# Row maxima subtracted in 256-column matmuls, and stored magnitudes of silu, in a one-core decoder layer

## What was changed

In self-attention VectorE now multiplies the transposed maxima by a per-partition 0/-1 column and writes them four times over (128 x 512) from PSUM to SBUF; ScalarE's 128 x 128 copy is gone. The subtraction then takes 8 matmuls of 256 columns with a stationary tile of ones, in place of 32 of 64 columns. In the up stage ScalarE stores, beside the rounded silu, its magnitude from the same input, and SyncE writes it to a new DRAM tensor; the order of two stores is swapped. The product-maximum stage reads the magnitudes in place of silu into six slots of its own and ScalarE no longer takes them there; the silu of blocks 0 and 1, which the down stage finds in SBUF, comes by two extra loads of 1.5 MB.

```diff
@@ -129,8 +129,8 @@
         beta_b, ones_v = sb("beta_b", [P, H]), sb("ones_v", [P, H])
         tri = sb("tri", [P, P], BF16)
         causal = sb("causal", [P, S], BF16)
-        top, top_t = sb("top", [P, HG, HW]), sb("top_t", [P, P])
-        lane, pick = sb("lane", [P, K]), sb("pick", [P, K, S])
+        top, top_t = sb("top", [P, HG, HW]), sb("top_t", [P, K, P])
+        lane, minus, ones = sb("lane", [P, K]), sb("minus", [P, K]), sb("ones", [P, S])
         p_t = sb("p_t", [P, 2, HG, K * S])
         a_rec = sb("a_rec", [P, H])
         att = sb("att", [P, 2, D])
@@ -319,12 +319,11 @@
                             rows = slice(h * HW, (h + 1) * HW)
                             nc.tensor.matmul(score[(1 - g) * S:(2 - g) * S, h, (K + f) * S:(K + f + 1) * S], k_t[u][rows, f, cols], q_t[u][rows, f, cols],
                                              start=(f == 0), stop=False, skip_group_check=True)
-                for f in range(K):
-                    for g in range(2):
-                        for h in range(HG):
-                            rows = slice(h * HW, (h + 1) * HW)
-                            mm = nc.tensor.matmul(score[(1 - g) * S:(2 - g) * S, h, (K + f) * S:(K + f + 1) * S], pick[rows, f, :],
-                                                  top_t[rows, g * S:(g + 1) * S], start=False, stop=(f == K - 1), skip_group_check=True)
+                for g in range(2):
+                    for h in range(HG):
+                        rows = slice(h * HW, (h + 1) * HW)
+                        mm = nc.tensor.matmul(score[(1 - g) * S:(2 - g) * S, h, K * S:2 * K * S], ones[rows, :],
+                                              top_t[rows, :, g * S:(g + 1) * S], start=False, stop=True, skip_group_check=True)
                 mm.then_inc(s["flipped"], 1)
 
             def attend(n, c, u, t):
@@ -434,11 +433,6 @@
                     wait(act, s["feat_done"], n * 2 - 1 + j)
                     nc.scalar.activation(f_exp[:, j, :, :], src[:, :, t * P:(t + 1) * P], ACT.Exp).then_inc(s["f_exped"], 1)
 
-            def top_out(n):
-                act.wait_ge(s["top_turned"], n + 1)
-                wait(act, s["flipped"], n)
-                nc.scalar.activation(top_t[:, :], score[:, 0, K * S:K * S + P], ACT.Copy).then_inc(s["top_moved"], 1)
-
             def exp(n):
 
                 act.wait_ge(s["flipped"], n + 1)
@@ -481,7 +475,6 @@
                         feat_exp(n + 1, b, u, t + 1)
                     elif not last:
                         feat_exp(n + 1, b + 1, 1 - u, 0)
-                    top_out(n)
                     if not (first and t == 0):
                         o_high(n - 1, 6 * t % 2)
                     item(PER * t)
@@ -579,7 +573,7 @@
             nc.vector.tensor_copy(causal[S:P, :], tri[S:P, S:P]).then_inc(s["consts_done"], 1)
             nc.vector.tensor_reduce(lane[:, :], ident[:, :].rearrange("p (h w) -> p w h", h=HG)[:, 0:K, :], AX, ALU.max).then_inc(s["consts_done"], 1)
             dve.wait_ge(s["consts_done"], 11)
-            nc.vector.tensor_scalar(pick[:, :, :], lane[:, :].unsqueeze(2).broadcast_to([P, K, S]), -1.0, None, ALU.mult).then_inc(s["consts_done"], 1)
+            nc.vector.tensor_scalar(minus[:, :], lane[:, :], -1.0, None, ALU.mult).then_inc(s["consts_done"], 1)
             dve.wait_ge(s["consts_done"], CONSTS_DVE)
 
             def features(n, u, t, r):
@@ -617,6 +611,13 @@
                 rows = slice(S, P) if g == 0 else slice(0, S)
                 nc.vector.tensor_tensor(delta[rows, :, 0:HW], v_n[u][rows, t, :, 0:HW], m_out[rows, g, :, :], ALU.subtract).then_inc(s["delta_done"], 1)
 
+            def spread(n):
+
+                dve.wait_ge(s["top_turned"], n + 1)
+                wait(dve, s["flipped"], n)
+                nc.vector.tensor_tensor(top_t[:, :, :], score[:, 0, K * S:K * S + P].unsqueeze(1).broadcast_to([P, K, P]),
+                                        minus[:, :].unsqueeze(2).broadcast_to([P, K, P]), ALU.mult).then_inc(s["top_moved"], 1)
+
             def update(n, g):
 
                 dve.wait_ge(s["mem_written"], n * 2 + g + 1)
@@ -667,6 +668,7 @@
                     n = b * 4 + t
                     r = t % 2
                     recall(n, 0, u, t)
+                    spread(n)
                     if not (first and t == 0):
                         o_low(n - 1, 0)
                     update(n, 0)
@@ -1463,6 +1468,8 @@
             def store_h(i):
                 sp.wait_ge(h_rounded, i + 1)
                 sp.dma_start(group(silu, i), flat(h_int, i)).then_inc(h_stored[i % 2], 16)
+                sp.wait_ge(abs_done, i + 1)
+                sp.dma_start(group(silu_abs, i), flat(h_abs, i)).then_inc(a_stored[i % 2], 16)
 
             def store_u(i):
                 sp.wait_ge(topped, 4 * i + 4)
@@ -1489,15 +1496,16 @@
                     load_x(i // NG + 2)
                 if i >= 1 and i + 1 < N:
                     load_g(i + 1)
+                if i >= 1:
+                    store_u(i - 1)
                 if i >= 2:
                     store_h(i - 2)
-                if i >= 1:
-                    store_u(i - 1)
             store_h(N - 2)
             store_h(N - 1)
             store_u(N - 1)
             for u in range(2):
                 sp.wait_ge(h_stored[u], 16 * N // 2)
+                sp.wait_ge(a_stored[u], 16 * N // 2)
             for s in range(4):
                 sp.wait_ge(u_stored[s], 16 * N // 4)
 
@@ -1527,6 +1535,7 @@
                 act.wait_ge(g_rounded, i + 1)
                 if i >= 2:
                     act.wait_ge(h_rounded, i - 1)
+                    act.wait_ge(abs_done, i - 1)
                 nc.scalar.activation(sig[:, i % 2, :], g_int[:, i % 2, :], ACT.Sigmoid, scale=ms[:, 1:2]).then_inc(sig_done, 1)
 
             def round_h(i):
@@ -1536,6 +1545,11 @@
                 if i >= 2:
                     act.wait_ge(h_stored[i % 2], i // 2 * 16)
                 nc.scalar.activation(h_int[:, i % 2, :], sig[:, i % 2, :], ACT.Copy, scale=ms[:, 2:3]).then_inc(h_rounded, 1)
+
+            def absolute(i):
+                if i >= 2:
+                    act.wait_ge(a_stored[i % 2], i // 2 * 16)
+                nc.scalar.activation(h_abs[:, i % 2, :], sig[:, i % 2, :], ACT.Abs, scale=ms[:, 2:3]).then_inc(abs_done, 1)
 
             high(1)
             act.wait_ge(gs_done, 2)
@@ -1565,7 +1579,10 @@
                         high(b + 1)
                     if j == 2 and i >= 1:
                         round_h(i - 1)
+                    if j == 3 and i >= 1:
+                        absolute(i - 1)
             round_h(N - 1)
+            absolute(N - 1)
 
         @block.gpsimd
         def _(pool):
@@ -1658,7 +1675,7 @@
         def sem(name):
             return nc.alloc_semaphore("pt_" + name)
 
-        h_abs, u_abs = sb("h_abs", [P, 2, F], I16), sb("u_abs", [P, 2, F], I16)
+        h_abs, u_abs = sb("h_abs", [P, R, F], I16), sb("u_abs", [P, 2, F], I16)
         prod = sb("prod", [P, 2, F])
         part, total, us = sb("part", [P, 1]), sb("total", [P, 1]), sb("us", [P, 1])
         w_in, w_int, w_deq = sb("w_in", [P, 4, D]), sb("w_int", [P, 2, D], I16), sb("w_deq", [P, 2, D])
@@ -1693,11 +1711,16 @@
             for i in range(N):
                 if i >= R:
                     sp.wait_ge(u_ready, i - R + 1)
-                    sp.wait_ge(h_ready, i - R + 1)
+                    sp.wait_ge(topped, i - R + 1)
                 sp.dma_start(slot(u_in, i), group(up, i)).then_inc(u_loaded[i % R], 16)
-                sp.dma_start(slot(h_in, i), group(silu, i)).then_inc(h_loaded[i % R], 16)
+                sp.dma_start(h_abs[:, i % R, :].rearrange("p (j t) -> p j t", j=4), group(silu_abs, i)).then_inc(h_loaded[i % R], 16)
+                if i in (N // 3, 2 * N // 3):
+                    u = i // (N // 3) - 1
+                    sp.dma_start(h_in[u][:, :, :], silu[u]).then_inc(h_kept[u], 16)
                 if i % 3 == 0 and i // 3 < W:
                     load_w(i // 3)
+            for u in range(2):
+                sp.wait_ge(h_kept[u], 16)
 
         @block.tensor
         def _(pe):
@@ -1723,8 +1746,6 @@
                 if i >= 2:
                     act.wait_ge(topped, i - 1)
                 nc.scalar.activation(wide(u_abs, i), slot(u_in, i), ACT.Abs, scale=ms[:, 3:4]).then_inc(u_ready, 1)
-                act.wait_ge(h_loaded[i % R], i // R * 16 + 16)
-                nc.scalar.activation(wide(h_abs, i), slot(h_in, i), ACT.Abs).then_inc(h_ready, 1)
                 if i % 3 == 2 and i >= 5 and i // 3 - 1 < W:
                     high(i // 3 - 1)
 
@@ -1773,10 +1794,10 @@
             nc.vector.tensor_tensor(ms[:, 7:8], ms[:, 6:7], us[:, :], ALU.mult).then_inc(us_done, 1)
             for i in range(N):
                 dve.wait_ge(u_ready, i + 1)
-                dve.wait_ge(h_ready, i + 1)
+                dve.wait_ge(h_loaded[i % R], i // R * 16 + 16)
                 if i >= 2:
                     dve.wait_ge(topped, i - 1)
```

(25 more changed lines are left out.)

## The program it belongs to

```python
# self-attention, for each segment of 64 tokens
scores = jnp.matmul(q, jnp.swapaxes(k, -2, -1)) * inv_sqrt_dk
scores = jnp.where(causal, -jnp.inf, scores)
A_dot = jnp.matmul(jax.nn.softmax(scores, axis=-1), v)
...
# feed-forward
def act_qdq(x):
    qmax = 2.0 ** (ACT_BITS - 1) - 1.0
    scale = jnp.maximum(jnp.max(jnp.abs(x)) / qmax, 1e-12)
    return jnp.clip(jnp.round(x / scale), -qmax - 1.0, qmax) * scale
...
x = act_qdq(x)
up = act_qdq(x @ lpbq_dequant(w_up).T)
gate = act_qdq(x @ lpbq_dequant(w_gate).T)
sig = fixed_qdq_u16(jax.nn.sigmoid(gate))
gate = act_qdq(gate * sig)
o = act_qdq(gate * up)
return o @ lpbq_dequant(w_down).T
```

## Baseline

| | us |
|---|---|
| median of three runs | 4111.43 |
| profiled execution | 4101.05 |
| its span in the profile | 4099.3 |
| TensorE matmul busy | 3695.7 (90%) |
| VectorE busy | 2639.7 (64%) |
| ScalarE busy | 1641.4 (40%) |
| GpSimd busy | 732.3 (18%) |

### Profiler output for the unedited kernel

How to read it: one execution, slowest core, us unless ns; L and a number is a source line. 1 busy time by engine, 2 the same in 40 slices (tenths; PEclk the granted TensorE clock), 3 DMA queues, 4 the chain that set the end, 5 groups by cost and what they waited for, 6 DMA issues and landing times. The chain is left out here.

```text
span 4099.3 us, 90956 instructions
## 1 busy us (share of the span) xinstructions
PE 3695.7 (90%) x38672; PEld 2998.5 (73%) x38672; DVE 2639.7 (64%) x4533; ACT 1641.4 (40%) x2001; POOL 732.3 (18%) x598
## 2 busy tenths in 40 slices
PE   6999999999999679999996999999999960299999
PEld 5777777777778567777775788887888850188887
DVE  3666666666666647667766766654666658676666
ACT  3333233332333233333332344443666659833332
POOL 1222222222222201111111000001211110022222
PEclk9999999999999889999998999999999985599999
DMA  2111111111110222222222333333776669855552
GB/s 78 36 38 36 49 38 36 36 39 49 38 34 28 65 71 72 70 68 83 71 70 75 125 146 147 147 139 139 289 262 250 258 256 415 328 210 203 217 206 75
DMA packets 157983, 511.67 MB, mean 125 GB/s; under 512 B 30528, under 2 KB 30528, under 8 KB 129472
## 3 DMA queue, kind: packets, MB, share of 16 engines
q1 hardware_dynamic: 157632, 506.54, 34.0%
HBM read 321.93 MB, written 184.55 MB: 124 GB/s over the span
## 5 line engine op out<-in xcount | busy, mean ns | idle before, releaser
L1874 PE MATMUL dn_acc<-ffn_wd_hi,dn_o_hi 128*128 128x512 f32 x768 | 299.6, 390 | 54.3 <-DVE dn_o_lo L1903 54.3
L1273 PE MATMUL ga_acc<-ffn_xt_hi,ffn_wg_hi 128*128 128x512 f32 x768 | 308.5, 402 | 0.6 <-DVE ffn_wg_lo L1368 0.6
L1514 PE MATMUL up_acc<-ffn_xt_hi,ffn_wu_hi 128*128 128x512 f32 x768 | 300.1, 391 | 6.8 <-PEq L1171 6.8
L1273 PE MATMUL ga_acc<-ffn_xt_hi,ffn_wg_lo 128*128 128x512 f32 x768 | 302.3, 394 | 0.0
L1273 PE MATMUL ga_acc<-ffn_xt_lo,ffn_wg_hi 128*128 128x512 f32 x768 | 301.2, 392 | 0.0
L1514 PE MATMUL up_acc<-ffn_xt_lo,ffn_wu_hi 128*128 128x512 f32 x768 | 299.8, 390 | 0.0
L1514 PE MATMUL up_acc<-ffn_xt_hi,ffn_wu_lo 128*128 128x512 f32 x768 | 299.7, 390 | 0.0
L1874 PE MATMUL dn_acc<-ffn_wd_lo,dn_o_hi 128*128 128x512 f32 x768 | 299.4, 390 | 0.0
L1874 PE MATMUL dn_acc<-ffn_wd_hi,dn_o_lo 128*128 128x512 f32 x768 | 299.2, 390 | 0.0
L522 POOL TENSOR_SCALAR_AFFINE_SELECT a_p_t<-a_p_t 128x1024 f32<-128x1024 f32 x128 | 174.0, 1382 | 593.8 <-ACT a_p_t L448 593.8
L1393 DVE TENSOR_REDUCE ffn_gate_max<-ga_stage 128x1 f32<-128x512 f32 x192 | 131.5, 685 | 215.2 <-ACT ga_stage L1320 215.1
(11 more groups left out here) (270 smaller groups left out, 9596.4 us busy)
## 6 DMA issues: line engine op xcount, KB each, us to landing
gate<-ga_stage SPq DMA_DIRECT2D x48, 1024.0 KB, 3.9
up_g_in<-gate SPq DMA_DIRECT2D x48, 1024.0 KB, 7.0
up<-up_stage SPq DMA_DIRECT2D x48, 1024.0 KB, 4.8
ffn_u_in<-up SPq DMA_DIRECT2D x48, 1024.0 KB, 18.7
ffn_u_in<-up SPq DMA_DIRECT2D x14, 3072.0 KB, 10.6
silu<-up_h_int SPq DMA_DIRECT2D x48, 512.0 KB, 2.6
ffn_h_in<-silu SPq DMA_DIRECT2D x48, 512.0 KB, 19.3
ffn_h_in<-silu SPq DMA_DIRECT2D x14, 1536.0 KB, 6.6
```

The costliest lines, as they stand in the source:

```text
L1273: mm = nc.tensor.matmul(acc[:, n % 4, :], w[:, k, j * P:(j + 1) * P], x[:, k, :], start=(k == 0 and m == 0), stop=(k == K - 1 and m == 2))
L1514: mm = nc.tensor.matmul(acc[:, n % 8, :], w[:, k, j * P:(j + 1) * P], x[:, k, :], start=(k == 0 and m == 0), stop=(k == K - 1 and m == 2))
L1874: mm = nc.tensor.matmul(acc[:, n % 4, :], o[:, n % 2, j, :], w[:, j, :], start=(j == 0 and m == 0), stop=(j == J - 1 and m == 2))
```

## Measured

Faster: a run takes 1.1% less time than it did.

The kernel with the change takes 4064.49 us, median of four runs (4057.85 to 4066.7), against 4111.56 us (4100.09 to 4114.89) for the kernel before on the same chip. The ratio is 0.9888, with a 95% interval of 0.9865 to 0.9910: 47 us faster. The profiled executions differ by less, 4099.3 against 4062.7 us of span, because that of before is near its fastest run.

| start of | before, us | after, us | difference |
|---|---|---|---|
| last normalisation of the self-attention's mix | 1405.9 | 1357.6 | -48.3 |
| first matmul of the gate stage | 2239.3 | 2193.2 | -46.1 |
| first matmul of the up stage | 2824.9 | 2778.9 | -46.0 |
| last matmul of the up stage | 3349.8 | 3303.8 | -46.0 |
| VectorE's reduction that opens the product-maximum stage | 3358.4 | 3316.3 | -42.1 |

What follows compares the result with a forecast made beforehand. The prediction took TensorE to bound self-attention and the up stage, and ScalarE to pace the product-maximum stage until DMA does. Its terms, -35 + 3 - 20 = -52 us, gave 4060 us, with a range of 4025 to 4092.

Steps and rivals of the forecast that it cites:

- Self-attention, forecast 35 us: Self-attention, bound by TensorE: three of four subtracting matmuls and weight loads go, columns stay, giving back 35 us over 64 steps.
- VectorE's new operation of 0.69 us: Self-attention: VectorE's new operation costs about 0.69 us but falls beside a projection on TensorE, so nothing was counted.
- 0.55 was forecast: Self-attention: about 0.55 us given back per step, from a span of 0.3 to 0.8 us.
- the subtraction's 1.42 us a step: Self-attention: 63.0 us busy and 23.8 us idle before the subtraction's matmuls, taken as 1.42 us in each of 61 steps.
- the 0.55 to 0.75 that were forecast: Self-attention: the 16 records of a step last 0.55 to 0.75 us with at least three row groups working together.
- some of that idle time stay: Self-attention: the saving of 0.3 to 0.8 us a step assumed some of the gap before the subtraction's matmuls stays.
- The up stage, forecast +3 us: Up stage, bound by TensorE: eight banks cover ScalarE's extra pass of about 2.0 us a group; 3 us for a longer tail.
- The product-maximum stage, forecast -20 us: Product-maximum stage, paced by ScalarE: without its second pass the limit turns to DMA, counted as 20 us saved.
- the gap between two limits: Product-maximum stage: about 211 us now under ScalarE, against 189 us for 78.6 MB at 415 GB/s.

## Looking back

### Why the sum of the prediction was right, and two of its terms were not

**The main cause.** The change makes the kernel 47 us faster (ratio 0.9888) because one matmul of 256 columns takes the place of four of 64 columns in the subtraction of the row maxima, on the engine that bounds self-attention, TensorE. Most of what that gives is not a shorter subtraction but the end of stalls in which TensorE had no instructions: of the 52 us that 63 steps became shorter, about 14 are the shorter step and about 38 the stalls. The self-attention half alone gives 55 us (ratio 0.9865, 0.9848 to 0.9881); with the copy moved to VectorE but the matmuls left at 64 columns the ratio is 1.0001. The other half, the stored magnitudes of silu, alone makes the kernel 7 us slower (ratio 1.0017, 1.0007 to 1.0026).

**Self-attention, forecast 35 us: too small, and its two parts mis-sized in opposite ways.** The prediction reckoned that columns stay and matmuls go, that TensorE's time passes through to the end, and that VectorE's new operation of 0.69 us costs nothing. That much held: of 1300 us TensorE was busy for 1261 before and 1275 after, the new operation took 0.69 us, and TensorE waited for it for 1.1 us in all. From the first to the last normalisation, 63 steps, a step took 21.01 us before ((1405.9 - 82.2) / 63) and 20.18 after ((1357.6 - 86.1) / 63), so 0.83 us less, where 0.55 was forecast. These 52 us are 48 at the end of self-attention, since the first normalisation came 3.9 us later, behind a stall of 2.1 us in the first step of the changed kernel; with the self-attention half alone it came only 0.5 us later. The step that failed is the reading of the subtraction's 1.42 us a step, 1.03 busy and 0.39 idle: it was taken for what every step has, and the saving was sought mainly in the busy part. But it is the average of two kinds of steps. In a step without a stall the subtraction took 0.81 us from its bulk to the next operation, and 0.65 after, near the middle of the 0.55 to 0.75 that were forecast; such a whole step went from 20.46 to 20.23 us, 0.23 less, or 14 us in 63 steps. The other 38 us are what the stalls took, 15 of them in 54 steps ahead of the subtraction, 1.35 us each on average, and four more just beside it, each costing more than its idle time (1.26 us for 1.02 in the step looked at). The prediction had some of that idle time stay; in 160 to 1300 us all of it left.

**What the stalls are.** They end in the middle of a row of equal matmuls with all operands ready, about once in four steps. The queue that brings instructions moved 276 packets, 4.52 MB, before, and 252 packets, 4.13 MB, after, while 3072 matmuls and as many weight loads went. So 6144 instructions are 24 packets: 256 instructions, or 128 pairs of a weight load and a matmul, to a packet of 16.4 KB. The row of short matmuls was 32 + 64 + 64 = 160 pairs (memory write, scores, subtraction), more than a packet; with 256-column matmuls it is 32 + 64 + 16 = 112 pairs, less than one. When the projection was used to cut the old row after 96 pairs, with not one instruction less, every such stall disappeared; the kernel was about 15 us faster (ratio 0.9964, 0.9951 to 0.9977), after paying some 21 us for the new order. That the row was too long is thus shown. That a packet was late is seen beside it in the trace before: all 19 such stalls of 160 to 1300 us ended 2.28 to 2.73 us after a packet of that queue had started, and the 76 of the four other kernels that kept the uncut row of 64-column matmuls ended 2.17 to 2.73 us after one. The 160 pairs of a row without a stall take 736.17 - 734.26 = 1.91 us, so 128 of them would take about 1.5 us, an estimate, which is less than the 2.3 us or more that passed from a packet's start until TensorE went on. A row of less than 128 pairs is no guarantee: the one stall of 2.1 us in the first step of the changed kernel fell in a row of 112, its end 2.3 us after a packet started, and why there is open. The Trainium skill, "Runtime: NRT & Kernel Launch", section "Instruction fetch mechanics", says that instructions are refilled in blocks of 16 KiB, 256 instructions, that the next block is fetched while the current one is executed, and that the cost of crossing a block is mostly hidden. By the block's size, the trace agrees; the cost was not hidden here.

**The up stage, forecast +3 us: held.** Its matmuls took as long as before (2824.9 to 3349.8 against 2778.9 to 3303.8 us), though ScalarE's busy time rose. After the last of them two more passes of 1.99 us stand on ScalarE before the stage can end, and the next one opened 3.9 us later in relation to the matmuls (-42.1 against -46.0).

**The product-maximum stage, forecast -20 us: wrong.** It lost time: its 48 products took 189.1 us against 181.7. The step that failed is the gap between two limits: ScalarE's, put at 211 us (16.8 of waiting, 187 of passes, 7 of weight copies), and the transfers', put at 189 us for the new kernel. Both were off. ScalarE's last pass of the stage ended 3554.5 - 3358.4 = 196 us after the reduction that opens it: 6 of the 16.8 us of waiting lie before that reduction, and a group took 3.87 us (181.7 / 47), weight copies included, where the sum of the durations has 4.05. And the bytes were counted without the down weights, 12 loads of 256 KB, 3.1 MB. Counted whole, 78.6 MB before at 416 GB/s are 189 us, and 81.8 MB after are 197 us. The transfers don't wait for ScalarE's first pass, since there are six slots to fill; in the trace before they ran from 3359 to about 3549 us. So they were only some 5 us short of ScalarE before the change, and 7.6 us were added to them: next to nothing to be had, and more than that to lose. The clue was a row of before, stretches of 40 us with a DMA share of 1.02 beside a ScalarE that was busy for 40.00 of 40: two limits in the same place, of which only one was lifted. The runs bear it out. With ScalarE's second pass simply left out and the same bytes loaded, the products took 181.6 us, as before. With the magnitudes stored and the two extra loads of 1.5 MB left out, 181.5 us; with them, 188.3. So all that the silu half could save, the transfers kept, and its extra bytes and its longer tail made the 7 us. The Trainium skill, "DMA: Bandwidth & Descriptors", section "Measured (HBM→SBUF, 128 partitions, SWDGE, issued from GpSimd)", has 425 GB/s for 16 MB on a core alone. The rows here, whose loads are issued by SyncE, agree with a ceiling near there: 415 to 418 GB/s in every full stretch of this stage that was read, in all eight kernels.

**How the total came out right.** Forecast -35 + 3 - 20 = -52 us; the traces show -48 + 4 + 5 (from the opening of the product-maximum stage to the down stage, -37.4 against -42.1), and 3 us lost in the rest, -37 us between two executions of which that of before was a quick one. The medians differ by 47 us; in which phase the other 10 us lie, two traces can't say. A self-attention term too small by 13 us and a product term too good by 25 us made a sum that missed the median by 4.5 us: by luck, two errors of opposite sign. The range held it, but half of the reasoning behind it did not.

### What to carry to other kernels

Where a fixed number of columns is streamed by many short matmuls, look for a layout that lets one stationary tile serve them all: here a copy that spread 128 columns to 512, on an engine with time to spare, bought matmuls of 256 columns and 0.83 us a step. Compare a step that stalled with one that did not before taking an average for every step. Count the instructions in the longest row of short ones; if they are more than a packet of instructions (256, or 128 pairs of a weight load and a matmul, here), a few long matmuls put in the middle are worth trying, with no change to the arithmetic, but they cost something themselves (0.33 us a step here). Before taking work off an engine, look at a stretch of the full stage for a second limit: a DMA share of 1.0 beside it means that the work is free already, and that each byte added will be paid.

### What the runs showed of the hardware that was not expected

- TensorE stalled for 0.3 to 2.8 us, with nothing to wait for in the list of waits, in rows of 160 short weight-load and matmul pairs. In rows of 96 it did not; in rows of 112 it did once, in the first step, for 2.1 us, and with the self-attention half alone once for 0.4 us ahead of the projection behind such a row. Every such stall of 160 to 1300 us before ended 2.28 to 2.73 us after an instruction packet had started. The place of the stall moved by four to five pairs from one block of four steps to the next (15 pairs left at 715 us, 20 at 799, 24 at 885, 29 at 969, 33 at 1057), as it would if it were bound to an address in the instruction stream.
- 16 matmul records of 32 x 256, spread over four row groups and two column halves, took 0.80 us of busy time a step, and 64 records of 32 x 64 in the same places, the same number of columns, 1.03 us, an average over steps with and without a stall; side by side, without a stall, the subtraction's bulk passed in 0.65 and 0.81 us. The pace of the short ones was about 15 ns a record (50.5 us for 3456, in the kernel with the row cut in two).
- Going from short matmuls to those of 512 columns and back cost about 0.1 us each time (0.33 and 0.31 us in place of 0.23), and the whole step with the projection put between them was 0.33 us longer, so interleaving them is not free.
